# Order of the DMA loads in an expert stage: early rows, spread W2 pieces, a later residual

## The diff under test

Constants: `END_LOAD, END_ADD = 12, 18`. SyncE asks for the rows of the first five tiles (before: three) ahead of anything else. The three late W2 pieces, which were asked for together behind those rows, are now asked for one behind each W1 of tiles 3, 4 and 5. GpSimd issues the load of `h_end` behind the scatter of tile 12 instead of tile 1, and adds `fbet` to it in eight parts, one behind each scatter of tiles 18 to 25, instead of in one operation behind the scatter of tile 8. VectorE's tail waits for all eight parts.

```diff
             sp.wait_ge(filled, 16)
             sp.wait_ge(placed, 16 * TOP * BATCH)
-            for i in range(W1_RING):
+            for i in range(X_RING):
                 load_rows(i)
-            sp.wait_ge(o_mm, BATCH)
-            sp.wait_ge(l_mm, BATCH)
-            for e in range(W2_LATE - 1, -1, -1):
-                sp.dma_start(w2[:, e, :], d["w2"][e]).then_inc(w2_in[e], 16)
             for i in range(W1_RING, TILES):
                 if i == FIXED:
                     sp.wait_ge(table_done, 1)
-                load_rows(i)
+                if i >= X_RING:
+                    load_rows(i)
                 load_first_weights(i)
+                if i == W1_RING:
+                    sp.wait_ge(o_mm, BATCH)
+                    sp.wait_ge(l_mm, BATCH)
+                if i < W1_RING + W2_LATE:
+                    e = W1_RING + W2_LATE - 1 - i
+                    sp.dma_start(w2[:, e, :], d["w2"][e]).then_inc(w2_in[e], 16)
...
-            dve.wait_ge(hb_done, 1)
+            dve.wait_ge(hb_done, CHUNKS)
             moments_end(0)
...
-                if i == 1:
+                if i == END_LOAD:
                     pool.dma_start(h_end[:, :].rearrange("p (j n) -> p j n", j=COLUMNS), in_columns(h_dram)
                                    ).then_inc(ends_in, 16)
-                if i == EXPERTS:
+                if END_ADD <= i < END_ADD + CHUNKS:
                     pool.wait_ge(ends_in, 16)
                     pool.wait_ge(ld_fin, 32)
-                    h3 = h_end[:, :].rearrange("p (j c) -> p j c", j=COLUMNS)
-                    pool.tensor_tensor(h3, h3, fbet[:, :].unsqueeze(1).to_broadcast([LEN, COLUMNS, DIM]),
+                    c = i - END_ADD
+                    rows = h_end[:, chunk(c)].rearrange("p (j n) -> p j n", j=PER)
+                    pool.tensor_tensor(rows, rows, fbet[:, :].unsqueeze(1).to_broadcast([LEN, PER, DIM]),
                                        ALU.add).then_inc(hb_done, 1)
```

More of the change, by code:

```diff
@@ L45 @@
 HALF = BATCH * IMG // 2
+END_LOAD, END_ADD = 12, 18
 GROUPS = 4
```

## The program it belongs to

```python
logits = jnp.einsum('bsd,ed->bse', tgt, Wr) + br
top_v, top_i = jax.lax.top_k(logits, 2)
top_w = jax.nn.softmax(top_v, axis=-1)
...
h = jnp.einsum('bsd,efd->bsef', tgt, W1) + b1      # 8 experts, 256 -> 1024
h = jax.nn.relu(h)
o = jnp.einsum('bsef,edf->bsed', h, W2) + b2       # 1024 -> 256
tgt2 = jnp.einsum('bsed,bse->bsd', o, router_w)
return _layer_norm(tgt + tgt2, gamma, beta)        # its caller adds h, the residual
```

## Where the time went without the edit

| | us |
|---|---|
| median of 3 runs | 498.78 (498.09 to 499.18) |
| the profiled execution | 495.99 |
| its span in the profile | 494.2 |
| TensorE (PE) busy | 434.7 (88%) |
| VectorE (DVE) busy | 265.5 (54%) |
| ScalarE (ACT) busy | 179.5 (36%) |
| GpSimd (POOL) busy | 146.4 (30%) |

### One profiled run, no edit

How to read it: one execution, slowest core, us unless ns; L and a number is a source line. 1 busy time by engine, 2 the same in 40 slices (tenths; PEclk the granted TensorE clock), 3 DMA queues, 4 the chain that set the end, 5 groups by cost and what they waited for, 6 DMA issues and landing times.

```text
span 494.2 us, 9168 instructions
## 1 busy us (share of the span) xinstructions
PE 434.7 (88%) x2828; PEld 367.7 (74%) x2828; DVE 265.5 (54%) x956; ACT 179.5 (36%) x591; POOL 146.4 (30%) x111
## 2 busy tenths in 40 slices
PE   6879789999999878997989999999999999999300
PEld 4666346666666667997879999999999999999300
DVE  0583967889888873423324843433443443343086
ACT  1355796767767312221211222222122122222032
POOL 4220011354435660121121831222122122112264
PEclk9969999999999899999989999999999999999855
DMA  8802256844344768978597577866849876663254
GB/s 302 255 23 55 99 206 221 248 139 124 123 125 120 235 244 228 399 190 206 144 233 211 155 215 183 259 168 166 254 133 247 224 207 190 170 183 98 32 158 132
DMA packets 37320, 90.25 MB, mean 183 GB/s; under 512 B 5420, under 2 KB 25036, under 8 KB 31324
## 3 DMA queue, kind: packets, MB, share of 16 engines
q1 hardware_dynamic: 28538, 77.32, 49.9%
q0 software_dynamic: 6864, 10.82, 11.3%
q10 hardware_dynamic: 1872, 1.55, 1.0%
HBM read 73.76 MB, written 15.90 MB: 181 GB/s over the span
## 4 chain that ended last, share of the span: by engine, by line
PE 64%; DMA 12%; DVE 10%; ACT 4%; issue 4%; POOL 3%; SPq 2%; DVEq 0%; POOLq 0%; ACTq 0%
PE bank L694 22%; PE bank L712 20%; DMA acc<-yrow,xrow 7%; PE bank L585 4%; PE bank L486 4%; PE bank L520 4%; PE bank L574 2%; DMA h_all<-in_txt 2%; POOL xg L1463 2%; DVE rate L1311 1%; PE bank L478 1%; PE bank L681 1%; DMA xrow<-xg 1%; PE bank L568 1%; DVE h_end L1395 1%
## 5 line engine op out<-in xcount | busy, mean ns | idle before, releaser
L694 PEld LDWEIGHTS bank<-xcol,w 128*128 128x128 f32 x1152 | 135.5, 194 | 6.5 <-issue 3.4
L694 PE MATMUL bank<-xcol,w 128*128 128x128 f32 x1152 | 136.5, 277 | 3.5 <-issue 2.6
L712 PE MATMUL bank<-w,hcol 128*128 (+1 forms) x576 | 130.1, 379 | 0.0
L1484 POOL DMA_INDIRECT acc<-yrow,xrow x36 | 56.1, 1558 | 214.4 <-DVE yrow L1338 123.5
L712 PEld LDWEIGHTS bank<-w,hcol 128*128 128x128 f32 x576 | 106.7, 190 | 13.1
L1331 DVE TENSOR_SCALAR hcol<-bank,w 128x128 f32<-128x128 f32 x144 | 40.5, 344 | 90.8 <-PE bank L694 90.8
L880 ACT ACTIVATE yrow<-bank,rate 128x256 f32<-128x256 f32 x36 | 17.1, 474 | 150.6 <-PE bank L712 150.6
L890 ACT ACTIVATE hcol<-bank,w 128x128 f32<-128x128 f32 x144 | 41.2, 368 | 52.2 <-PE bank L694 52.2
L1338 DVE SCALAR_TENSOR_TENSOR yrow<-brow,rate,yrow 128x256 f32<-128x256 f32 x36 | 17.4, 485 | 60.2 <-ACT yrow L880 60.2
L1463 POOL DMA_INDIRECT xg<-hn_all,numbers x32 | 36.9, 1154 | 21.0 <-ACT hn_all L832 12.3
L585 PE MATMUL bank<-w_out,yt 128*113 128x256 f32 x128 | 32.4, 397 | 2.2 <-DVE yt L1072 2.0
(11 more groups left out here) (141 smaller groups left out, 481.7 us busy)
## 6 DMA issues: line engine op xcount, KB each, us to landing
w<-in_w SPq DMA_DIRECT2D x36, 1028.0 KB, 6.9
w<-in_w SPq DMA_DIRECT2D x8, 1024.0 KB, 8.6
decs<-dec_dram SPq DMA_DIRECT2D x16, 452.0 KB, 4.2
xrow<-xg SPq DMA_DIRECT2D x36, 129.5 KB, 2.9
brow<-in_b SPq DMA_DIRECT2D x36, 128.0 KB, 3.8
h_end<-h_dram POOLq DMA_DIRECT2D x1, 1808.0 KB, 17.2
acc<-hn_all SPq DMA_DIRECT2D x16, 112.0 KB
h_dram<-h_all SPq DMA_DIRECT2D x16, 112.0 KB
```

The costliest lines, as they stand in the source:

```text
L694: mm = pe.matmul(dst, w1[i % W1_RING][:, at:at + P], xcol[i % RING][:, k, :], start=(k == 0), stop=(k == KD - 1))
L712: mm = pe.matmul(dst, hcol[i % RING][:, k, :], w2[:, bass.ds(e, 1), k * DIM:(k + 1) * DIM], start=(k == 0), stop=(k == KF - 1))
L1484: pool.indirect_dma_start(acc, bass.IndirectOffsetOnAxis(xrow[i % X_RING][:, X_TOKEN:X_TOKEN + 1].bitcast(U32), 0), yrow[i % Y_RING][:, :] ...
```

## On the chip

The kernel now needs 0.91% more time.

| | before | changed |
|---|---|---|
| median of 20 runs each, us | 496.81 (492.04 to 502.82) | 503.89 (497.05 to 510.55) |
| the profiled execution, us | 495.99 | 506.84 |
| its span, us | 494.2 | 504.9 |

The changed kernel is slower, by about 1%: ratio 1.0091, 95% interval 1.0053 to 1.0128. The ratio leaves out executions more than 1.5% above the fastest of their kernel, which are nine of the twenty of the changed one and two of the other, so it comes out smaller than the 7.1 us between the medians (1.4%).

What follows compares the result with a forecast made beforehand. TensorE was taken to set the pace in the 36 expert tiles, at about 7.25 us a steady tile, so only its waits could be won: 498.8 - 7.4 + 5.4 = 496.8 us, range 491.6 to 500.4.

Steps and rivals of the forecast that it cites:

- 7.4 us of TensorE's waits removed from the early tiles: Tiles 6 to 8 and a later xcol copy: waits of 2.47, 0.98, 2.04 and 0.35 us plus 1.60 us lower clock.
- 5.4 us of new ones behind tile 12: Around tiles 16 to 20: new TensorE waits from the moved residual load, expected 3 to 7 us, say 5; sum uses 5.4.
- The step that failed first: Tiles 6 to 8: the first four early losses belong to the residual's load; moving it wins about 7 us.
- spreading the three late W2 pieces costs nothing: Early tiles: asking for these pieces separately costs nothing there, since they are needed from tile 5 on.
- The second step: Around tiles 16 to 20: the load moved behind tile 12 brings 3 to 7 us of new waits, say 5.
- room for the load: Behind tile 12: DMA engines busy 0.67, leaving 2.4 us a tile, so the load's 10 us need four tiles.
- The wait for a late copy of the turned rows by VectorE: After the early tiles: 0.35 us lost behind GpSimd's one large addition, to be won by splitting it.
- Its eight parts: GpSimd's split addition: eight parts of about 1.2 us each fit beside VectorE's work.
- A way to the slower side: Load at tile 12 costs as much or more, row loads await register loads, clock drops: 500.3 us; slower 0.24.

## Afterwards

### Why the prediction was wrong

Forecast was a gain of 2 us, 498.8 to 496.8: 7.4 us of TensorE's waits removed from the early tiles, against 5.4 us of new ones behind tile 12. The kernel became 0.91% slower (1.0053 to 1.0128), 496.81 to 503.89 us in the medians, a loss of 7.1 us. That the forecast time is the median of the kernel before is chance: the sum began from a median of three runs, 2.0 us above that of twenty.

**The main cause: the residual's load, moved behind the scatter of tile 12, holds up the W1 of tile 16.** The 1.8 MB are issued by GpSimd 1.5 us ahead of that W1 and share the 16 DMA engines with it: until it landed, GpSimd's queue took 54.5% of them and SyncE's 43.1%. The W1 took 17.3 us to land instead of a median 6.6. TensorE waited 7.13 us for it and ran the next product in 6.22 us instead of 3.84, at a granted clock of 0.59: 9.5 us. Three traces of the changed kernel show 9.5, 4.5 and 11.5 us of such late waits and clock (2.3 of the 4.5 are a wait for the rows of tile 17); three of the kernel before have none there. With only an eighth of that load issued, and all else as in the changed kernel, the late wait is gone, the stage of the tiles (first turning of rows to last second product) takes 268.1 us instead of 277.9, and the kernel takes 497.02 us, no different from before. With all of it in eight pieces behind eight tiles the kernel takes 497.11 us. So what costs is that it comes in one piece. The Trainium skill ("DMA: Bandwidth & Descriptors", section "Queues, rings and completion order") says that a DMA engine with work in several queues takes turns between them; the shares and the longer landing agree with that.

**The step that failed first: that nearly all of the early waits, 7 us in tiles 6 to 8, "belong to the residual's load" and would go with it.** I had read this from their order in one trace: a load landing in 17.2 us, slow scatters beside it, then waits. But with the load gone from there the scatters of tiles 1, 2 and 3 hardly got faster. In the chain of waits of the changed kernel they are these (start, duration, what):

```profile
216.96 10.32 DMA acc<-yrow,xrow
...
227.55 9.71 DMA acc<-yrow,xrow
...
237.52 8.67 DMA acc<-yrow,xrow
```

In the kernel before the same three took 8.81, 11.37 and 9.08 us in that view. The waits for rows and for W1 in the early tiles, clock included, came to 7.1, 2.6 and 5.1 us in three traces of the kernel before (mean 4.9) and to 4.75, 3.3 and 4.5 us in three of the changed one (mean 4.2). So 0.8 us was won where I had counted about 7, and the 7 was itself the highest of three executions.

Part of the reason is probably the other half of the change: it asks for a W2 piece of 1 MB right behind the W1 of tile 5, at 216.80 us, just ahead of the scatter that begins at 216.96. With GpSimd's half alone (the load behind tile 12 and the eight additions), where the W2 pieces stay ahead, the early waits were 1.7 us; with SyncE's half alone (the new order of the loads), where the residual's load stays behind tile 1, they were 7.4 us, clock included; in the five traces with that load gone from tile 1 and the W2 pieces spread, 3.1 to 4.75 us, mean 3.8. Set against the 4.9 of before, these put some 3 us down to the load and some 2 us to the spread pieces, so "spreading the three late W2 pieces costs nothing" was likely wrong too. Two of these four figures come from one trace each, which is little beside the spread of the others.

**The second step: the size of the new waits.** Their place was right (tiles 16 to 20 were named, tiles 16 and 17 it is), and that the load isn't removed but moved was right. The term was set at "3 to 7 us, say 5" (the sum has 5.4); it measured 9.5, 4.5 and 11.5, mean 8.5 us. I had counted the time in which the DMA engines are idle, a third of each tile, as room for the load, which would then take four tiles. It doesn't wait for idle time: the engines' share was 0.97 from 300 to 323 us, the load landed in 18.6 us, about two and a half tiles, and the W1 asked for behind it came late. Eight pieces in the same tiles did find room. The delay also hit a transfer with less time in hand than the load had met at its old place. In the kernel before, the W1 of tile 5 was asked for just ahead of the residual's load and 12.5 us before its product began at 225.46:

```profile
212.99 0.38 SPq L352 DMA_DIRECT2D w<-in_w  x1
```

```profile
213.93 1.20 POOL L1488 DMA_DIRECT2D h_end<-h_dram  x1
```

It landed in 8.4 us, and the next W1 in 12.1, also in time. In the changed kernel the W1 of tile 16 was asked for after that load and 10.2 us before TensorE was ready (304.59 to 314.81); in another execution only 7.2 us (305.33 to 312.55), and there the wait was 9.89 us. Behind tile 8 the expert is looked up in a register first, which lies between the b2 load at 303.11 and the W1 at 304.59. The three traces of the changed kernel and the one with GpSimd's half alone go about with how far behind the load that W1 was asked for: 0.3, 1.35, 1.5 and 2.7 us, and TensorE waited 1.8, 7.2, 7.1 and 9.9 us for it.

**What was right.** The wait for a late copy of the turned rows by VectorE (`xcol`; 0.35 us in the first trace, 0.36 and 1.11 in two more) is gone with the split addition, 0.6 us in the mean. Its eight parts took 1.82 us each, not 1.2, and no TensorE wait follows them. A way to the slower side was named: the load at tile 12 costing as much as before or more, with row loads held by the register lookups and a clock drop. The load did cost more and two of three traces show a clock drop, but it held up W1 more than rows, no run took the lookups away, and the price was too low: 1.5 us above the kernel before was forecast (500.3 against 498.8), 7.1 came.

The sum, from three traces of each: waits and clock won early 0.8 + 0.6 us, lost late 8.5 us, net 7.1 us; the stages differ by 277.0 - 269.6 = 7.3 us in the means, the medians of the times by 7.1 us. That the last two agree is partly luck: the traced executions themselves differ by 9.1 us in the mean, 1.8 of it in the begin of the tiles. Against the forecast, 6.0 us were missing on the side of the gains (7.4 - 1.4) and 3.1 us on that of the new waits (8.5 - 5.4).

What stays open: with SyncE's half alone the kernel took 500.49 us, ratio 1.0132, but in only four runs, and its traced stage of 271.2 us is as long as the longest of the kernel before (271.15). How much the new order of the loads costs by itself isn't settled. Nor did any run put the whole load behind another late tile, or the W1 of tile 16 ahead of it.

### What to carry to other kernels

A load that is taken off a busy stretch and put elsewhere has to be priced at the new place: find which transfer is asked for right behind it, how long that takes alone, and how much time it has in hand before its reader is ready. If the load can be cut, cut it: one piece of 1.8 MB cost 4.5 to 11.5 us here, eight pieces of it behind tiles 12 to 19 under 1 us in one trace. Idle time of the DMA engines, counted over a stretch, says that the bytes fit, not that one burst does. And a wait that follows a slow transfer in one trace isn't yet caused by it; two more traces of the kernel before would have shown early waits of 2.6 to 7.1 us, and that the sum to be won was smaller.

### What the runs showed of the hardware

- One and the same program came to its expert tiles at 190.8, 191.6 and 195.4 us. The granted clock was 1.00, 1.00 and 0.84 in 40 to 50 us of these three executions. Differences of 4 us ahead of the place of a change need not come from it.
- A GpSimd addition of 113x4096 took 9.43 us in the kernel before, and one small VectorE operation (128x1, L1311), usually 0.22 us, took 7.08 us beside it and ended with it (at 282.0 us both). Cut to 113x512 the parts took 1.82 us each, and no wait of TensorE came from them.
- A wait of TensorE has a second price that varies. After 7.13 us of waiting the first product took 6.22 us, after 9.89 us 5.47, after 2.04 us 5.44; after 1.90 us it took 5.44 in one execution, and after 1.93 us the usual 3.81 in another.
